# Experts with W1 stationary, fetched per tile by ScalarE, and a new order of the attention half's side work

### What does this kernel compute?

```python
h2 = rmsnorm(x, ln2_w)
top1 = jnp.argmax(h2 @ Wr + br, axis=-1).reshape(-1)
xt = h2.reshape(-1, DIM)
u = jnp.einsum('td,edf->tef', xt, W1) + b1        # W1: 8 x 128 x 512
u1, u2 = (u[..., :HID], u[..., HID:])             # HID = 256
act = u1 * jax.nn.sigmoid(u2)
y_all = jnp.einsum('teh,ehd->ted', act, W2) + b2  # W2: 8 x 256 x 128
y = jnp.take_along_axis(y_all, top1[:, None, None], axis=1)[:, 0, :]
return x + y.reshape(batch, seq, DIM)
```

### What was edited?

In the experts, W1 becomes the stationary operand in four blocks of 128 columns and the turned rows the moving one, so the hidden values come out with hidden units on partitions and go into `down` without being turned. b1 is packed behind W1 (array `W1b`) as one column for each block and is added by ScalarE's sigmoid (as its bias) and by VectorE's gating. ScalarE reads the expert's number for every tile and copies that expert's W1 and b1 (516 columns) into one of four static slots, two tiles ahead. The weight ln2 is applied where the turned rows are copied, no longer to all of W1 in one pass. In the attention, the tables AT_... get new times: the C0 pieces and the scatters of both halves move, and A1's `z` to `qkv23` come later in the second half.

```diff
@@ -60,10 +60,13 @@
 FULL = TOKENS // P
 TILES = TOKENS // P + E
 RING = 8
+SLOTS = 4
 GROUP = 4
 PAIR = 2
 ROW = 2 * D + 4
-BIAS = 2 * HID + D
+BIAS = D
+UP = 2 * HID + 2 * HID // P
+HB = HID // P
 assert TILES % RING == 0
 SPARE_BASE = SPARE - FULL * P
 ENTRIES = TILES + 2
@@ -106,11 +109,11 @@
 RUNS = {"A0": (1, 0), "A1": (1, 1), "C1": (-1, 1), "C0": (0, 0), "P1": (0, 1)}
 BANKLESS = ("norm", "gate", "keep", "scatter0", "scatter1", "scatter2", "scatter3")
 
-AT_C = dict(norm=0, gate=8, proj01=18, proj23=21, keep=56, rank=45, scatter0=61, scatter1=61.5, scatter2=67, scatter3=67.5)
-AT_A = dict(up0=2, up1=5, z=30, x1T=57, qkv01=61, qkv23=65, qT=88, kT=92)
-
-AT_A1 = dict(up0=0, up1=2, z=8, x1T=25, qkv01=28.5, qkv23=32, qT=79, kT=83)
-AT_C0 = dict(norm=3, gate=24, proj01=36, proj23=39, keep=75, rank=76, scatter0=80, scatter1=80.5, scatter2=84, scatter3=84.5)
+AT_C = dict(norm=0, gate=8, proj01=18, proj23=21, keep=50, rank=45, scatter0=87.5, scatter1=87.6, scatter2=91, scatter3=91.1)
+AT_A = dict(up0=0, up1=5, z=30, x1T=57, qkv01=61, qkv23=65, qT=88, kT=92)
+
+AT_A1 = dict(up0=2, up1=7, z=30, x1T=56, qkv01=60, qkv23=63, qT=88, kT=92)
+AT_C0 = dict(norm=0, gate=8, proj01=18, proj23=21, keep=53, rank=45, scatter0=58, scatter1=58.1, scatter2=63.5, scatter3=63.6)
 
 AT_P1 = dict(qkv01=0, qkv23=1, qT=26, kT=28)
 AT_A0 = dict(up0=30, up1=33, z=38, x1T=56, qkv01=60, qkv23=63, qT=88, kT=91)
...
@@ -318,17 +321,17 @@
         xT = carve[:, 0:256].rearrange("p (n d) -> p n d", d=D)
         sig = carve[:, 256:768].rearrange("p (n d) -> p n d", d=HID)
         hid = carve[:, 768:1280].rearrange("p (n d) -> p n d", d=HID)
-        hidT = carve[:, 1280:1792].rearrange("p (n d) -> p n d", d=HID)
         z_stats = carve[:, 1792:1792 + 6 * RING].rearrange("p (n x) -> p n x", x=6)
         z_mv = carve[:, 1856:1856 + 2 * RING].rearrange("p (n x) -> p n x", x=2)
         z_arg, z_rs, z_tmp = [carve[:, 1920 + RING * i:1920 + RING * i + RING] for i in range(3)]
 
         x_in = stage[:, 0:RING * ROW].rearrange("p (n x) -> p n x", x=ROW)
         x_number = x_in[:, :, 2 * D:2 * D + 1]
-        w_1 = probs[:, 0:2].rearrange("p n j t -> p (n j t)").rearrange("p (e f) -> p e f", e=E)
-        w_2 = probs[:, 2].rearrange("p j t -> p (j t)").rearrange("p (e k d) -> p e k d", e=E, k=2)
-        late_probs = probs[:, 3].rearrange("p j t -> p (j t)")
-        z = late_probs[:, 0:RING * D].rearrange("p (n d) -> p n d", d=D)
+        spent = probs[:].rearrange("p n j t -> p (n j t)")
+        w_2 = spent[:, E * UP:E * UP + E * HID].rearrange("p (e k d) -> p e k d", e=E, k=HB)
+        w_all = spent[:, 0:E * UP].rearrange("p (e f) -> p e f", f=UP)
+        w_1 = resid[:].rearrange("p t d -> p (t d)")[:, 0:SLOTS * UP].rearrange("p (n f) -> p n f", f=UP)
+        z = spent[:, E * UP + E * HID:E * UP + E * HID + RING * D].rearrange("p (n d) -> p n d", d=D)
         z_out = carve[:, 1984:1984 + RING * D].rearrange("p (n d) -> p n d", d=D)
         number_kept = sb("number_kept", [P, RING])
         number_spare = sb("number_spare", [P, RING])
@@ -339,7 +342,7 @@
         O = [ctx.enter_context(nc.psum_tensor(f"outputs{i}", [P, CH], F32)) for i in range(2)]
         M = [ctx.enter_context(nc.psum_tensor(f"misc{i}", [P, CH], F32)) for i in range(2)]
 
-        PX, PU, PH, PY = M, [S2[0][:, i, :] for i in range(2)], [S2[1][:, i, :] for i in range(2)], O
+        PX, PU, PY = M, [S2[0][:, i, :] for i in range(2)], O
 
         first_loaded = sem("first_loaded")
         second_loaded = sem("second_loaded")
...
@@ -504,7 +505,7 @@
             sp.dma_start(first[:], first_in).then_inc(first_loaded, 16)
             for c in range(NC):
                 load_u(0, c)
-            for dst, src in ((late, late_in), (bias_in[:, 0:2 * HID], b1), (bias_in[:, 2 * HID:], b2)):
+            for dst, src in ((late, late_in), (bias_in, b2)):
                 sp.dma_start(dst[:], src).then_inc(late_loaded, 16)
             sp.wait_ge(x1_kept, 1)
             load_u(1, 0)
@@ -525,7 +526,7 @@
                 body(b, True)
             body(B - 2, False)
             sp.wait_ge(probs_used, B * NU + PROBS)
-            sp.dma_start(w_1, W1.rearrange("e p f -> p e f")).then_inc(moe_loaded, 16)
+            sp.dma_start(w_all, W1b.rearrange("e p f -> p e f")).then_inc(moe_loaded, 16)
             sp.dma_start(w_2, W2.rearrange("e (k p) d -> p e k d", p=P)).then_inc(moe_loaded, 16)
             fill(sp, range(0, E, 2))
             sp.wait_ge(rows_ready, 1)
...
@@ -717,32 +719,33 @@
 
             def tile_step(k, j, it):
                 i = j % 2
+                need(act, hid_ready, k - 1)
+                fetch(k + 2, (j + 2) % SLOTS)
                 act.wait_ge(up_ready, k + 1)
-                need(act, hid_ready, k - 1)
-                nc.scalar.activation(sig[:, i, :], PU[i][:, HID:], ACT.Sigmoid).then_inc(sig_ready, 1)
-                if not isinstance(k, int) or k >= 1:
-                    turned(k - 1, (j - 1) % 2)
+                for f in range(HB):
+                    ins = nc.scalar.activation(sig[:, i, P * f:P * f + P], PU[i][:, P * (HB + f):P * (HB + f) + P], ACT.Sigmoid,
+                                               bias=w_1[:, j % SLOTS, 2 * HID + HB + f:2 * HID + HB + f + 1])
+                ins.then_inc(sig_ready, 1)
                 turn_at(k + 2, j % 2)
 
-            def turned(k, i):
-                act.wait_ge(hid_turned, k + 1)
-                need(act, y_ready, k - 1)
-                nc.scalar.activation(hidT[:, i, :], PH[i][:, 0:HID], ACT.Copy).then_inc(hidT_ready, 1)
+            def fetch(k, n):
+                e = act.value_load(tile_expert[0:1, bass.ds(k, 1)], min_val=0, max_val=E - 1)
+                nc.scalar.activation(w_1[:, n, :], w_all[:, bass.ds(e, 1), :].squeeze(1), ACT.Copy).then_inc(w1_staged, 1)
 
             def turn_at(k, i):
                 need(act, up_ready, k - 1)
                 act.wait_ge(x_turned, k + 1)
-                nc.scalar.activation(xT[:, i, :], PX[i][:, 0:P], ACT.Copy).then_inc(xT_ready, 1)
-
-            act.wait_ge(moe_loaded, 16 * 2)
-            nc.scalar.activation(w_1.rearrange("p e f -> p (e f)"), w_1.rearrange("p e f -> p (e f)"), ACT.Copy,
-                                 scale=ln2_col).then_inc(w1_scaled, 1)
+                nc.scalar.activation(xT[:, i, :], PX[i][:, 0:P], ACT.Copy, scale=ln2_col[:]).then_inc(xT_ready, 1)
+
             fill(act, range(1, E, 2))
             act.wait_ge(table_ready, 1)
+            act.wait_ge(moe_loaded, 16 * 2)
+            act.wait_ge(x2_kept, B * NC)
+            for k in range(2):
+                fetch(k, k)
             turn_at(0, 0)
             turn_at(1, 1)
             over_tiles(act, tile_step)
-            turned(TILES - 1, (TILES - 1) % 2)
 
 
         @block.vector
@@ -808,7 +811,7 @@
 
             def late_constants():
                 dve.wait_ge(late_loaded, 16 * LATE_DMAS)
-                link(v.tensor_tensor(bias_in[:, 2 * HID:], bias_in[:, 2 * HID:], bo_b[0:E, :], ALU.subtract))
+                link(v.tensor_tensor(bias_in[:], bias_in[:], bo_b[0:E, :], ALU.subtract))
                 link(v.tensor_copy(bias_split[:, 0, :], bias_in[:]))
                 link(v.tensor_tensor(bias_rest[:], bias_in[:], bias_split[:, 0, :], ALU.subtract))
                 link(v.tensor_copy(bias_split[:, 1, :], bias_rest[:]))
@@ -1035,10 +1038,15 @@
             link(v.tensor_tensor(mine_x[:], mine[:], expert_no[:].unsqueeze(1).to_broadcast(each), ALU.mult))
             link(v.tensor_reduce(exp_f[:], mine_x[:], AX_X, ALU.add))
             v.tensor_copy(tile_expert[:], exp_f[:]).then_inc(table_ready, 1)
-            def gated(k, i):
+            def gated(k, j):
+                i = j % 2
                 dve.wait_ge(sig_ready, k + 1)
-                need(dve, hid_turned, k - 1)
-                v.tensor_tensor(hid[:, i, :], PU[i][:, 0:HID], sig[:, i, :], ALU.mult).then_inc(hid_ready, 1)
+                need(dve, y_ready, k - 1)
+                for f in range(HB):
+                    span = slice(P * f, P * f + P)
+                    ins = v.scalar_tensor_tensor(hid[:, i, span], PU[i][:, span], w_1[:, j % SLOTS, 2 * HID + f:2 * HID + f + 1], sig[:, i, span],
+                                                 ALU.add, ALU.mult)
+                ins.then_inc(hid_ready, 1)
 
             def result(k, j, it):
 
...
@@ -1283,26 +1291,23 @@
                 need(pe, xT_ready, k - 1)
                 nc.tensor.transpose(PX[j % 2][:, 0:P], x_in[:, j, 0:D], idm[:]).then_inc(x_turned, 1)
 
-            def up(k, j, e):
+            def up(k, j, it):
                 pe.wait_ge(xT_ready, k + 1)
+                pe.wait_ge(w1_staged, k + 1)
                 need(pe, hid_ready, k - 1)
-                mm(PU[j % 2], xT[:, j % 2, :], w_1[:, bass.ds(e, 1), :].squeeze(1), start=True, stop=False)
-                mm(PU[j % 2], ones_bf[:], bias[:, bass.ds(e, 1), 0:2 * HID].squeeze(1), start=False, stop=True).then_inc(up_ready, 1)
-
-            def turn_hidden(k, j):
```

(51 more changed lines are left out.)

### What did one profiled run look like?

How to read it: one execution, slowest core, us unless ns; L and a number is a source line. 1 busy time by engine, 2 the same in 40 slices (tenths; PEclk the granted TensorE clock), 3 DMA queues, 4 the chain that set the end, 5 groups by cost and what they waited for, 6 DMA issues and landing times. The chain is left out here.

```text
span 595.9 us, 11646 instructions
## 1 busy us (share of the span) xinstructions
PE 464.7 (78%) x3206; PEld 222.8 (37%) x3213; DVE 374.2 (63%) x1239; ACT 338.2 (57%) x464; POOL 184.4 (31%) x239
## 2 busy tenths in 40 slices
PE   4623786899989879998987998989995149999960
PEld 1412342344335324433533433433332126655540
DVE  7575474768766687865867785531153815767781
ACT  3200654758866676885775786769893224443430
POOL 3000431201363331335341226342115200344354
PEclk9766797989999999998999998779997559999995
DMA  3003121421031202113112102121003542232311
GB/s 115 18 0 104 62 64 64 147 82 51 27 101 60 90 29 79 51 39 112 59 53 70 54 27 80 70 74 36 1 1 104 197 127 56 77 95 80 89 54 35
DMA packets 28253, 40.73 MB, mean 68 GB/s; under 512 B 3176, under 2 KB 15656, under 8 KB 28208
## 3 DMA queue, kind: packets, MB, share of 16 engines
q1 hardware_dynamic: 24144, 32.03, 17.1%
q0 software_dynamic: 2816, 6.89, 3.5%
q10 hardware_dynamic: 1248, 1.29, 0.7%
HBM read 24.60 MB, written 15.57 MB: 67 GB/s over the span
## 5 line engine op out<-in xcount | busy, mean ns | idle before, releaser
L684 ACT ACTIVATE probs<-scores 128x1024 f32<-128x1024 f32 (+1 forms) x320 | 278.5, 941 | 109.5 <-PE scores L1219 108.1
L1238 PE MATMUL outputs<-probs,v_pad 128*32 128x512 f32 (+3 forms) x1536 | 165.3, 519 | 17.9 <-POOL probs L611 13.9
L1219 PE MATMUL scores<-qT,kT 64*128 64x512 f32 (+3 forms) x768 | 136.7, 417 | 26.6 <-ACT probs L684 15.2
L611 POOL TENSOR_SCALAR_AFFINE_SELECT probs<-probs 128x512 f32<-128x512 f32 x128 | 83.7, 667 | 236.7 <-ACT probs L684 236.5
L1219 PEld LDWEIGHTS scores<-qT,kT 64*128 64x128 f32 x768 | 65.6, 192 | 135.1 <-ACT probs L684 93.5
L649 POOL DMA_INDIRECT out<-oT,number_out x40 | 38.8, 969 | 72.9 <-DVE oT L1086 63.8
L1238 PEld LDWEIGHTS outputs<-probs,v_pad 128*32 128x32 f32 x1536 | 34.5, 111 | 64.5 <-issue 30.0
L980 DVE STREAM_TRANSPOSE oT<-outputs 128x512 f32<-128x512 f32 x32 | 22.5, 707 | 47.2 <-PE outputs L1238 43.9
L1289 PE MATMUL scores<-probs,oT 128*128 x80 | 45.7, 654 | 1.0 <-ACT oT L735 0.5
L583 POOL DMA_INDIRECT xs_rows<-routed,slot x32 | 33.6, 1050 | 16.4 <-DVE slot L937 7.9
L722 ACT ACTIVATE oT<-scores 128x256 f32<-128x256 f32 x40 | 15.4, 384 | 38.2 <-PE scores L1290 32.5
(11 more groups left out here) (180 smaller groups left out, 604.3 us busy)
## 6 DMA issues: line engine op xcount, KB each, us to landing
qT<-q_spill SPq DMA_DIRECT2D x128, 64.0 KB
stage<-xs_rows SPq DMA_DIRECT2D x42, 130.0 KB, 2.0
q_spill<-q_parts SPq DMA_DIRECT2D x16, 256.0 KB, 3.0
kT<-k_spill SPq DMA_DIRECT2D x64, 64.0 KB
stage<-in_uT SPq DMA_DIRECT2D x8, 256.0 KB, 5.0
k_spill<-k_parts SPq DMA_DIRECT2D x32, 64.0 KB
probs<-in_W SPq DMA_DIRECT2D x1, 2048.0 KB, 11.0
xs_rows<-zero_rows SPq DMA_DIRECT2D x1, 1300.0 KB, 12.7
```

The source lines that it names most:

```text
L611: nc.gpsimd.affine_select(out=pr, in_=pr, pattern=[[0, GH], [1, P]], compare_op=ALU.is_ge, fill=0.0, base=0, channel_multiplier=-1).then_i ...
L684: nc.scalar.activation(dst, S2[n % 2][:, :, 0:w], ACT.Exp, scale=float(HD) ** -0.5).then_inc(scores_read, 1)
L1219: ins = mm(S2[n % 2][:, m, at:at + w], kT[rows, g, P * i:P * i + P], qT[rows, pair, g, CH * (c + 1) - w:CH * (c + 1)], start=True, stop=Tr ...
L1238: ins = mm(O[unit["out"] % 2][32 * j:32 * j + 32, CH - w:CH], v_pad[:, i, g, :], probs[:, u % PROBS, j, at:at + w], start=unit["first"], s ...
```

### How long did it take before?

| | us |
|---|---|
| median of 3 runs | 597.22 (594.92 to 598.58) |
| profiled execution: its own time | 597.69 |
| profiled execution: span | 595.9 |
| TensorE busy in the span | 464.7 (78%) |
| VectorE busy | 374.2 (63%) |
| ScalarE busy | 338.2 (57%) |
| GpSimd busy | 184.4 (31%) |
| mean granted TensorE clock | 0.898 of full speed |

### What did the forecast say?

The prediction took TensorE as the expert loop's limit before the change and VectorE after it. From 597 us it took 12 for the loop and 3 for the attention, giving 582 us, 8 times in 10 between 571 and 593.

### What happened to the run time?

Change in run time: -4.3%.

The changed kernel takes 571.41 us (median of 4 runs, 570.29 to 572.87), the one before 597.30 in the same comparison: a ratio of 0.957, with a 95% interval of 0.954 to 0.961. The profiled execution's span fell from 595.9 to 568.5 us, 27.4 us.

| stage | before, us | after, us | difference |
|---|---|---|---|
| start to the first score matmul | 58.8 | 55.5 | -3.3 |
| attention, to the last output transpose | 396.8 | 387.3 | -9.5 |
| routing of the last half sequence, to the first turn of expert rows | 27.9 | 27.6 | -0.3 |
| expert loop, to the last b2 matmul | 92.9 | 79.3 | -13.6 |
| last norms and stores | 19.5 | 18.8 | -0.7 |

A forecast was written before the change was run, and what follows sets the result against it.

The forecast's parts named there:

- The loop was to gain 12 us: Expert loop: VectorE becomes the limit, with waits 1.95 us a tile, 0.3 less than now, 12 us over 40 tiles.
- VectorE was to be busy for 1.76 us of a tile: Expert loop: VectorE's time a tile rises from 1.62 to about 1.76 us as the gate becomes two operations.
- the 0.28 of the forecast: VectorE's gate in the expert loop: one 424 ns operation becomes two of about 0.28 us.
- TensorE was to need only 1.4 us a tile: Expert loop: 16.89/8 less 0.72 us a tile for the b1 matmul and two turns leaves about 1.4 us.
- that part: Expert loop, TensorE: the product with W1 in four short pieces streams as many columns as before, held equal.
- ScalarE was to need 1.43 us a tile: Expert loop: 516-column copy about 0.6 us, two sigmoids at 0.277 and the rows' copy; unhidden number read comes on top.
- The feared chain of number read, copy and sigmoid: Expert loop: ScalarE's in-order chain does not overlap; a tile costs 2.4 us, the loop loses 6 us, giving 603 us.
- The attention was to gain 3 us: Attention: new times take scatters away from diagonal units at sequence ends; only 3 us, as masks also wait for exponentials.
- Nothing was to change ahead of the attention: Start of the kernel: no term given; the sum takes only 12 and 3 us from 597.
- Routing and last stores were to stay: After the attention: the routing tail and the last stores stay, with no gain in the sum.

### Why was the prediction right on the loop and too low on the gain?

The kernel took 571.41 us, 0.4 us inside the lower end of the forecast (582 us, 571 to 593). The main cause of the 26 us is the expert loop: with b1's matmul and the turns of the hidden rows taken from TensorE, eight tiles went from 18.03 us to 15.2 to 15.5, and the loop from 92.9 to 79.3 us. With the expert change alone, under the old order of the attention's side work, the kernel took 581.32 us against 597.31. No run takes b1's matmul and the turns apart. The second cause is the new order of the attention's side work, above all of GpSimd's scatters: with the new time tables alone the kernel took 588.73 us.

- **The loop was to gain 12 us with VectorE as the new limit, 1.95 us a tile.** It gained 13.6 us at 1.92 us a tile. VectorE was to be busy for 1.76 us of a tile and is for 1.78 to 1.82: each of the two gating operations takes 0.346 us instead of the 0.28 of the forecast, but they overlap and take 0.61 together, against 0.56. That VectorE is the limit was shown by giving it one gating operation instead of two, with b1 left out of the gated half: eight tiles fell by another 1.0 us, to 14.4, of which TensorE is busy for 95 to 97%.
- **TensorE was to need only 1.4 us a tile.** It needs 1.76 to 1.77 (14.04 and 14.16 us in eight tiles). The step failed by taking the busy times of single groups of matmuls, b1's 13.1 us and the turns' 15.6 over 40 tiles, as time that the engine gets back, 0.72 us a tile. The groups overlap one another on the engine: in eight tiles before the change the six groups of matmuls add up to 24.4 us, while TensorE was busy for 16.89. That busy time fell only to 14.16 us, 0.34 us a tile. The chain of work that ended last, where each stretch of time counts once, gives b1 and the turns 0.22 us each before, and it shows that the product with W2 became slower:

```profile
531.32 0.22 PE scores L1290
531.54 0.22 PE scores L1296 x2
531.76 0.45 PE outputs L1304 x4
```

  This is one tile before (b1, the turns, W2). After, in the same view:

```profile
505.85 0.89 PE scores L1300 x8
506.75 0.55 PE outputs L1309 x4
507.29 0.06 PE outputs L1310
507.35 0.12 PE misc L1292
```

  The product with W1 in four pieces takes 0.89 us in most tiles and up to 1.15, as before (0.89 to 1.12), so that part held. The product with W2 takes 0.55 to 0.71 us where 0.45 was usual and 0.71 the longest. The mistake cost the prediction nothing, since VectorE ended the tile; but TensorE has little margin, which is why a shorter gate brought only 1.0 us in eight tiles.
- **ScalarE was to need 1.43 us a tile.** It is busy for 1.45 (11.61 us in eight tiles), but by luck: the copy took 633 ns instead of 0.6 us, each sigmoid 354 instead of 277, the copy of the rows 367 instead of 277, which adds up to 1.71 us, and successive operations overlap. The feared chain of number read, copy and sigmoid, which was to give 603 us (a sum that leaves out the 3 us of the attention), did not end the tile: the gate's wait for the sigmoid is 0.3 us in 16 tiles.
- **The attention was to gain 3 us.** It gained 9.5 us. This is the mis-sized term. The mechanism was named rightly, but only a small share of the 9.4 us that matmuls waited for masks was given to the scatters. Nearly all of it went: 1.7 us is left. With the scatters alone put back into the attention units where they stood before (each sequence has 40 units), the waits are 9.8 us again, and the kernel takes 578.55 us, two thirds of the way to the 581.32 us that all old tables give. What was also left out is that some of these waits are followed by the lower granted clock of TensorE: with the old tables TensorE waited 1.97 us for a mask behind two scatters, and the next 3.4 us ran at 1.2 GHz. It is not so for each: of the five waits of 1.4 us or more between 130 and 430 us before the change, the lower clock went with two. The waits cost time without it as well: with the scatters at their old times, of which the second half's then stood one or two units earlier than before, the waits were 5.5 us, the lower clock had 6.8 us as after the change, and the attention was 3.8 us longer. How the 9.5 us divide between the two is open.
- **Nothing was to change ahead of the attention.** The first score came 3.3 us earlier. The bias tile lost its columns for b1, so VectorE's fill at the start shrank from 2560 to 512 columns and 2.19 to 0.48 us, and it stood ahead of the recurrence. With a fill of the old length put back the recurrence's first operation moved from 6.2 back to 8.4 us and the first score to 58.3 us; the kernel took 574.34 us, which is not clear of 571.41. Over all traces the first score moved by 1.6 us on average, so part of the 3.3 is chance.
- **Routing and last stores were to stay.** They moved by 0.3 and 0.7 us.

The sum of 582 us was 10.6 us too high. By the two spans the attention has 6.5 us of that, the start 3.3, the loop 1.6 and routing and stores 1.0; that is 1.8 us more than 10.6, since the spans fell by 27.4 us and the medians by 25.9, and 0.3 us is rounding.

### What carries over to other kernels?

A queue that carries both urgent work (masks that TensorE waits for) and work that nobody waits for soon (scatters) is worth reordering even where its engine is busy for a third of the time: read the single longest waits on it, and what stands ahead of them in its queue, and take them at full value. Size what is taken from TensorE by the chain or by the busy time of a stretch, not by the busy time of single groups, which overlap. When a buffer shrinks, look also at what fills it: a fill at the start can stand on the path.

### What did the runs show of the hardware?

- On VectorE, an operation with a value for each partition from a column and two tensors (gate: add, then multiply, 128 columns) took 346 ns where an addition of two tensors with one of them in PSUM took 281 ns for the same columns.
- On ScalarE, the copy of 128 columns went from 277 to 367 ns when it got a scale for each partition from a column, 90 ns more. The Trainium skill, on the page "ScalarE: Activation LUTs", section "What ACT_TABLE_LOAD costs", puts such an operand at about 93 ns; the trace agrees.
- With the expert change alone, under the old time tables, the granted clock fell to 0.50 right behind a stretch of 3.7 us in which TensorE had been busy for 1.84 us, with most of a wait of 1.97 us in it, and stayed there for 3.4 us although TensorE was busy for 3.27 us of them. A wait does not always bring this: in the kernel before, a wait of 1.99 us at 170 to 172 us had no fall behind it.
